# A mixture-of-experts stage that takes both groups of 512 tokens through each weight chunk

**Profiler page.** How to read it: one execution, slowest core, us unless ns; L and a number is a source line. 1 busy time by engine, 2 the same in 40 slices (tenths; PEclk the granted TensorE clock), 3 DMA queues, 4 the chain that set the end, 5 groups by cost and what they waited for, 6 DMA issues and landing times. The chain is left out here.

```text
span 4291.8 us, 41358 instructions
## 1 busy us (share of the span) xinstructions
PE 3554.7 (83%) x13568; PEld 1899.8 (44%) x13568; DVE 2219.3 (52%) x3664; ACT 1385.0 (32%) x1710; POOL 1617.9 (38%) x1602
## 2 busy tenths in 40 slices
PE   6997699999798899849999987877977754976976
PEld 5775533333376733323333325665323222433444
DVE  3222566656344455456555534756655654554543
ACT  1010145555312145503444442120442421331332
POOL 1111000000000000007788857664734756777750
PEclk9998789999898999978999997988988866997987
DMA  4444412220232322244333314442534436122110
GB/s 147 146 126 140 130 38 45 45 45 18 77 136 100 106 56 49 50 127 91 84 81 75 74 33 157 147 169 94 122 91 101 109 105 173 54 72 81 55 55 13
DMA packets 385640, 388.25 MB, mean 90 GB/s; under 512 B 241297, under 2 KB 248529, under 8 KB 385121
## 3 DMA queue, kind: packets, MB, share of 16 engines
q1 hardware_dynamic: 316512, 243.73, 20.9%
q0 software_dynamic: 55168, 136.70, 11.2%
q10 hardware_dynamic: 13824, 6.17, 0.6%
HBM read 285.49 MB, written 100.96 MB: 90 GB/s over the span
## 5 line engine op out<-in xcount | busy, mean ns | idle before, releaser
L964 DVE TENSOR_REDUCE cross_mx<-cross_ps_a 128x1 f32<-128x512 f32 x1024 | 659.7, 686 | 421.6 <-PE cross_ps_a L859 417.4
L560 POOL DMA_INDIRECT late_rows<-table,late_idx x640 | 653.8, 1022 | 278.0 <-issue 194.1
L936 ACT ACTIVATE cross_p<-cross_ps_b 128x1024 f32<-128x1024 f32 x512 | 524.4, 1024 | 533.1 <-PE cross_ps_b L883 530.0
L869 PE MATMUL cross_ps_o<-cross_p,cross_v 128*33 128x512 f32 x2048 | 548.3, 614 | 0.3
L1444 POOL IOTA pos_pos_i<- 128x320 int32 x2 | 1.7, 864 | 1313.0 <-POOLq L86 1313.0
L859 PE MATMUL cross_ps_a<-cross_kst,cross_qst 96*128 96x512 f32 x1024 | 372.8, 442 | 91.6 <-DVE cross_oT L1011 54.2
L883 PE MATMUL cross_ps_b<-cross_qst,cross_kst 97*128 97x512 f32 x1024 | 376.4, 449 | 4.8 <-PE cross_ps_o L869 4.8
L505 POOL DMA_INDIRECT cross_rows<-table,cross_idx x320 | 303.3, 948 | 197.6 <-DMA cross_idx<-idx 96.5
L171 PE MATMUL moe_m<-moe_wh,moe_xh 128*128 128x512 f32 x640 | 267.1, 417 | 85.7 <-DVE moe_lo L1325 31.0
L883 PEld LDWEIGHTS cross_ps_b<-cross_qst,cross_kst 97*128 97x128 f32 x1024 | 155.9, 191 | 394.4 <-issue 391.5
L859 PEld LDWEIGHTS cross_ps_a<-cross_kst,cross_qst 96*128 96x128 f32 x1024 | 203.9, 199 | 216.3 <-DVE cross_mx L964 117.2
(11 more groups left out here) (480 smaller groups left out, 5752.3 us busy)
## 6 DMA issues: line engine op xcount, KB each, us to landing
moe_raw<-in_L_ffn_W_experts SPq DMA_DIRECT2D x32, 1024.0 KB, 5.6
table<-ctx_kv POOLq DMA_DIRECT2D x32, 512.0 KB, 8.5
cross_kst<-k_hi SPq DMA_DIRECT2D x64, 256.0 KB, 4.9
moe_raw<-in_L_ffn_W_qkv SPq DMA_DIRECT2D x12, 1024.0 KB, 6.5
late_rows<-table,late_idx POOLq DMA_INDIRECT x640
v<-ctx_vo POOLq DMA_DIRECT2D x8, 1056.0 KB, 8.9
cross_v<-v SPq DMA_DIRECT2D x32, 264.0 KB, 6.4
ctx_x<-in_ctxT SPq DMA_DIRECT2D x8, 1024.0 KB, 5.5
```

The source lines that it names most:

```text
L560: pool.indirect_dma_start(self.rows[u][:, s, :], None, self.table.rearrange("(n a) -> n a", a=1), bass.IndirectOffsetOnAxis(self.idx[u][:, ...
L869: mm = pe.matmul(ps_o[u % 2][64 * i:64 * i + V1, :], v[u][:, s if KT == 1 else 2 * s + i, :], p[s % PR][:, i * HALF:(i + 1) * HALF], start ...
L936: act.activation(p[s % PR][:, :], ps_b[s % 2][:, :], ACT.Exp, scale=SCALE).then_inc(exp_done[s % 2], 1)
L964: dve.tensor_reduce(mx[:, a, i:i + 1], ps_a[i][:, :], X, ALU.max).then_inc(a_free[i], 1)
```

**Timings so far.**

| what | value |
|---|---|
| median of 3 runs | 4279.17 us (4277.47 to 4282.1) |
| profiled execution | 4293.47 us, span 4291.8 us |
| TensorE (PE) busy | 3554.7 us, 83% |
| VectorE (DVE) busy | 2219.3 us, 52% |
| ScalarE (ACT) busy | 1385.0 us, 32% |
| GpSimd (POOL) busy | 1617.9 us, 38% |
| DMA | 388.25 MB, mean 90 GB/s |

**Task.**

```python
x = x + _L0_xattn_ref(_layernorm(x), ctx_1024, ...)          # ends in  attn @ Wo.T + bo
# _L0_ffn_ref, on x = _layernorm(x):
qkv = (x @ W_qkv + b_qkv).reshape(B, S, 3, H, hd)
...
gate = softmax(x @ W_gate + b_gate)
top_g, top_i = jax.lax.top_k(gate, 2)
combine = jnp.sum(jax.nn.one_hot(top_i, E) * top_g[..., None], axis=2)
expert_out = jnp.einsum('bsd,edf->bsef', x, W_experts) + b_experts
moe_out = jnp.einsum('bsef,bse->bsf', expert_out, combine)
```

**Modification.** The loop over groups is gone. Activations, accumulators and gates exist for both groups at once; each weight chunk is loaded and split once, and used for group 0 and then group 1. There is one raw buffer in place of two. For v, the expert biases and the experts, the second group's outputs go to the four banks tb. The order is wo0, wo1, q0, k0, q1, k1, v0, v1 and then every expert for both groups. q and k are evicted and stored by tiles of 128 features, each with its own semaphore, and the six sampling halves have new places.

```diff
+    EXPERTS = [f"e{e}" for e in range(E0)]
+    M_USES = ["wo0", "wo1", "q0", "k0", "q1", "k1", "v0", "be0"] + [e + "_0" for e in EXPERTS]
+    TURNS = ["ao0", "ao1", "ln0", "ln1"]
+    SECOND = ["v1", "be1"] + [e + "_1" for e in EXPERTS]
+    T_USES = [["ao0", "ao1", "ln0", "gate0", "ln1", "gate1", "comb0"] + SECOND, TURNS + ["comb1"] + SECOND,
+              TURNS + SECOND, TURNS + SECOND]
+    m_use = M_USES.index
+    t_use = lambda c, name: T_USES[c].index(name)
...
+        raw = t.sb("raw", [P, C, D])
...
+        dsem, hi_done, lo_done, vo_done = t.sem("dve_steps"), t.sem("hi_done"), t.sem("lo_done"), t.sem("vo_done")
+        ln_done, lg_done, ex_done, comb_done, combT_done, out_done = (
+            t.sem(n) for n in ("ln_done", "lg_done", "ex_done", "comb_done", "combT_done", "out_done"))
+        hl_out, v_out, x_out = t.sems("hl_out", 4), t.sems("v_out", 4), t.sem("x_out")
+        SCORES_AT = {"q1": 0, "be1": 1, "e1_1": 2, "e4_0": 3, "e6_1": 4, "e7_1": 5}
+        OUTPUT_AT = {"k1": 0, "e0_0": 1, "e2_0": 2, "e4_1": 3, "e7_0": 4, "end": 5}
...
+                if n > 0:
+                    sp.wait_ge(lo_split, n)
+                sp.dma_start(raw[:, :, :], chunks[n].rearrange("(c p) n -> p c n", p=P)).then_inc(raw_in, 16)
...
+            def store_qk(i):
+                g, kind = QK[i]
+                for o in range(C):
+                    sp.wait_ge(lo_done, i * C + o + 1)
+                    for src, dst in ((hi, (q_hi, k_hi)[kind]), (lo, (q_lo, k_lo)[kind])):
+                        sp.dma_start(dst.rearrange("(g c p) t -> g p c t", c=C, p=P)[G0 + g, :, o, :].bitcast(F32),
+                                     src[:, o, :].bitcast(F32)).then_inc(hl_out[o], 16)
...
+            sp.dma_start(ao[0][:, :, :], as_[:, tiles_of(0), :]).then_inc(ao_in[0], 16)
             load_chunk(0)
+            sp.dma_start(ao[1][:, :, :], as_[:, tiles_of(1), :]).then_inc(ao_in[1], 16)
+            sp.dma_start(rows[:, 0, :], row_of(bo, D)).then_inc(w_in, 16)
+            for g in range(NG):
+                sp.dma_start(acc[g][:, :, :], xs[:, tiles_of(g), :]).then_inc(x_in[g], 16)
+            load_chunk(1)
...
+            load_chunk(2)
+            load_chunk(3)
+            store_qk(0)
+            store_qk(1)
+            store_qk(2)
+            load_chunk(4)
+            store_qk(3)
+            load_chunk(5)
+            store_v(0)
+            store_v(1)
+            for n in range(6, KS):
+                load_chunk(n)
...
+            def chunk(w, g, name, weights_left):
+                pe.wait_ge(lo_split, w + 1)
+                wk = lambda c, r: (wh[w % 2][:, c, r], wl[w % 2][:, c, r])
+                xk = lambda c, r: (xh[g][:, c, r], xl[g][:, c, r])
+                left, right = (wk, xk) if weights_left else (xk, wk)
+                for o in range(4):
+                    if name in M_USES:
+                        out, full = m[o], m_full[o]
+                        pe.wait_ge(m_free[o], m_use(name) + 1)
+                    else:
+                        out, full = tb[o], t_full[o]
+                        pe.wait_ge(t_out[o], t_use(o, name) + 1)
+                    product(pe, out[:, :], lambda c: left(c, slice(o * P, (o + 1) * P)),
+                            lambda c: right(c, slice(0, D)), C).then_inc(full, 1)
...
+            for g in range(NG):
+                pe.wait_ge(ao_in[g], 16)
+                turn(ao[g], f"ao{g}")
+            turned("ao0")
+            chunk(0, 0, "wo0", False)
+            turned("ao1")
+            chunk(0, 1, "wo1", False)
+            pe.wait_ge(ln_done, 1)
+            turn(ln[0], "ln0")
+            turned("ln0")
+            chunk(1, 0, "q0", True)
+            pe.wait_ge(w_in, 16 * 6)
+            gate(0)
+            pe.wait_ge(ln_done, 2)
+            turn(ln[1], "ln1")
+            chunk(2, 0, "k0", True)
+            turned("ln1")
+            chunk(1, 1, "q1", True)
+            gate(1)
+            chunk(2, 1, "k1", True)
+            chunk(3, 0, "v0", False)
+            for g in range(NG):
...
+            chunk(3, 1, "v1", False)
+            for g in range(NG):
...
+            for e in range(E0):
+                for g in range(NG):
+                    chunk(4 + e, g, f"e{e}_{g}", False)
...
+            free = None
+            if n >= 2:
+                kind, name = LAST[n - 2]
+                free = (m_full[3], m_use(name) + 1) if kind == "m" else (t_full[3], t_use(3, name) + 1)
+            split(act, dve, raw[:, :, :], wh[n % 2][:, :, :], wl[n % 2][:, :, :], (raw_in, 16 * (n + 1)), free,
+                  (hi_split, n + 1), lo_split)
...
+            def high_parts(name, g):
+                for c in range(C):
+                    act.wait_ge(t_full[c], t_use(c, name) + 1)
+                    act.copy(xh[g][:, c, :], tb[c][:, :]).then_inc(xh_done, 1)
+            def whole(name, g):
+                if g > 0:
+                    act.wait_ge(t_full[0], t_use(0, f"gate{g - 1}") + 1)
+                for c in range(C):
+                    act.copy(xT[:, c, :], tb[c][:, :]).then_inc(xT_done, 1)
+            def qk(i):
+                g, kind = QK[i]
+                name = "qk"[kind] + str(g)
+                for o in range(C):
+                    if i > 0:
+                        act.wait_ge(hl_out[o], 32 * i)
+                    act.wait_ge(m_full[o], m_use(name) + 1)
+                    act.activation(hi[:, o, :], m[o][:, :], ACT.Identity,
+                                   bias=qk_c[:, kind * C + o:kind * C + o + 1]).then_inc(hi_done, 1)
...
+            split_chunk(act, None, 0)
+            high_parts("ao0", 0)
+            high_parts("ao1", 1)
+            split_chunk(act, None, 1)
+            act.wait_ge(m_full[3], m_use("wo0") + 1)
+            high_parts("ln0", 0)
+            whole("ln0", 0)
+            split_chunk(act, None, 2)
+            act.wait_ge(w_in, 16 * 6)
+            qk(0)
+            act.wait_ge(m_full[3], m_use("wo1") + 1)
+            high_parts("ln1", 1)
+            whole("ln1", 1)
+            gate(0)
+            qk(1)
+            qk(2)
+            sample("q1")
+            split_chunk(act, None, 3)
+            gate(1)
+            qk(3)
...
+            def qk(i):
+                g, kind = QK[i]
+                name = "qk"[kind] + str(g)
+                for o in range(C):
+                    dve.wait_ge(hi_done, i * C + o + 1)
+                    dve.scalar_tensor_tensor(out=lo[:, o, :], in0=m[o][:, :], scalar=qk_c[:, kind * C + o:kind * C + o + 1],
+                                             in1=hi[:, o, :].bitcast(F32), op0=ALU.add, op1=ALU.subtract).then_inc(m_free[o], 1)
+                    dve.wait_ge(m_free[o], m_use(name) + 2)
+                    dve.sem_inc(lo_done, 1)
...
+            def banks(name):
+                return [(m[n], m_full[n], m_free[n], m_use(name)) if name in M_USES else
+                        (tb[n], t_full[n], t_out[n], t_use(n, name)) for n in range(TT)]
+            def values(g):
+                for n, (out, full, free, use) in enumerate(banks(f"v{g}")):
+                    if g > 0:
+                        dve.wait_ge(v_out[n], 16 * g)
+                    dve.wait_ge(full, use + 1)
+                    dve.tensor_tensor(vo[:, n, :, 0:HD], out[:, :].rearrange("p (h d) -> p h d", h=H),
+                                      rows[:, 1, :].rearrange("p (h d) -> p h d", h=H), ALU.add).then_inc(free, 1)
+                    dve.wait_ge(free, use + 2)
+                    dve.sem_inc(vo_done, 1)
...
+            low_parts("ao0", 0, 0)
+            low_parts("ao1", 1, C)
+            dve.wait_ge(w_in, 16)
+            for g in range(NG):
+                dve.wait_ge(x_in[g], 16)
+                for n in range(TT):
+                    steps.did(dve.tensor_tensor(acc[g][:, n, :], acc[g][:, n, :], rows[:, 0, :], ALU.add))
+            steps.settle()
+            split_chunk(None, dve, 1)
+            attended(0)
+            normalize(0)
+            attended(1)
+            low_parts("ln0", 0, 2 * C)
+            split_chunk(None, dve, 2)
+            normalize(1)
             dve.wait_ge(w_in, 16 * 6)
...
+            qk(0)
+            gate(0)
+            low_parts("ln1", 1, 3 * C)
+            choose(0)
+            qk(1)
+            qk(2)
+            sample("q1")
+            split_chunk(None, dve, 3)
+            gate(1)
+            choose(1)
+            qk(3)
+            sample("k1")
+            split_chunk(None, dve, 4)
+            values(0)
+            values(1)
+            split_chunk(None, dve, 5)
+            biases(0)
+            biases(1)
+            sample("be1")
+            for e in range(E0):
+                for g in range(NG):
+                    expert(e, g)
+                    if g == 1 and e < E0 - 2:
+                        split_chunk(None, dve, 6 + e)
+                    sample(f"e{e}_{g}")
+            sample("end")
```

(175 more changed lines are left out.)

101 lines of the change are left out of this document (4 added, 97 removed).

**Outcome.** Run time went down by 2.4%.

The changed kernel takes 4176.81 us (median, 4173.3 to 4180.09), against 4280.64 us of the kernel before on the same chip: a ratio of 0.9758 (95% interval 0.9741 to 0.9775), 104 us less.

The account below looks back on a forecast made before the run. TensorE was taken to bound the first mixture stage and GpSimd's gathers the second. Gains of 33 and 53 us sum to 86 us, less a few for unseen waits: 4197 us, range 4165 to 4245.

Parts of the forecast that it names:

- The first stage's 33 us: First mixture stage: net gain of 33 us from TensorE's gaps removed, with its run of matmuls the same before and after.
- 30 us of waits for the norms and the evictions of k: First mixture stage: TensorE's two layer norm waits, 16.5 us, and two waits for k's eviction, 13.8 us, would be covered.
- 5 us for a new wait: First mixture stage: the new order makes TensorE wait once more, some 5 us, for the first group's transposed inputs.
- the slow matmuls after each gap: First mixture stage: about 8 us more gained, an estimate, as slow matmuls behind the covered gaps go.
- The second stage's 53 us: Second mixture stage: ends at 2937 us against 2989.6 us, a gain of 53 us, with the gathers as floor.
- six halves of gathers with one wait: Second mixture stage: six halves of gathers at 53.7 us each take 322 us, plus 15 us for one wait left.
- the last landing, scores and output: Second mixture stage: 25 us added behind the gathers for the last rows' landing, scores and output.
- The floor: Second mixture stage: GpSimd's gathers bound it, to 2897 us before added terms; TensorE's own work would end near 2905 us.
- Halved loads and splits "off the path": First mixture stage: TensorE sets the end, so halving the chunk loads and splits gains nothing there; no size given.
- The case against it: Both mixture stages: single hi and lo hold three evictions each, 86 us; full banks cost another 16 us: 4295 us.

**Why the prediction was right, and where a term was too small.**

I forecast 4197 us, 4165 to 4245; the kernel took 4176.8 us. Of the 20 us between, 16 us are the first stage's gain, which I had too small.

**The cause.** The change made the kernel 104 us faster mainly because TensorE now has the second group's work to do in places where it waited for VectorE. In the first mixture stage (375.8 us before, 326.6 us after) its waits fell from 54.7 to 19.0 us, and its same 1308 matmuls were busy 13.6 us less: 49.3 us, against 49.2 us of the stage. With the same loads, splits and banks, but the two layer norms put back in TensorE's way, this stage took 347.2 us and the kernel 4212.6 us. That shows the cause for the layer norms. The 13.8 us of waits for the evictions of k went with two changes at once, the new order and q and k stored by tiles; which of them did it, no run tells apart.

**The first stage's 33 us were too few: 49.2 us.** The mechanism was as forecast; the term was mis-sized in both parts, the waits and the slow matmuls behind them. I took 30 us of waits for the norms and the evictions of k, and charged 5 us for a new wait. The waits fell by 35.7 us: the new wait, 4.3 us for the low parts of the first group's normed inputs, stands in place of similar ones ahead of the gate and of the second group, 7.2 us, that I did not count. Nor did I count that the wait for the low parts ahead of the first product falls from 7.6 to 4.2 us, with the second group's transposes put into it. And I put the slow matmuls after each gap at 8 us, without a row for it; TensorE's busy time fell by 13.6 us. In the kernel before, the first product begins after a wait of 7.58 us:

```profile
1138.41 0.79 PE L171 MATMUL moe_m<-moe_wh,moe_xh 128*128 128x512 f32 x1 [7.58 <-DVE moe_xl L1282]
```

Right after it, and later in the same chunk, the windows read (stretch, length, then busy time and count of PE, PEld, DVE, ACT and POOL, granted clock, DMA share, GB/s):

```profile
1138.40:1144.00 5.60, 5.59 (x13) 4.45 (x14) 3.99 (x4) 1.51 (x1) 0.00 (x0) 0.50 0.32 99
1146.00:1152.00 6.00, 6.00 (x28) 4.92 (x27) 1.38 (x2) 0.00 (x0) 0.00 (x0) 1.00 0.11 44
```

TensorE is busy throughout both, but it gets through 13 matmuls in 5.6 us at a granted clock of 0.50, the lower of its two levels (1.2 of 2.4 GHz), and through 28 in 6.0 us at 1.00. The mean granted clock of the stage rose from 0.89 to 0.94 with the waits gone. The gate's 64 small matmuls alone, which used to come right after a wait, fell from 12.1 to 7.3 us.

**The second stage's 53 us were right: 53.0 us.** I had the stage after the change end with the gathers that GpSimd makes for the second layer's sampling, and it does: TensorE ends at 2841 us, the last half's rows arrive 20 us later, and the next stage starts 47 us after TensorE's last matmul. The terms came close: six halves of gathers with one wait took 340 us (I had 322 and 15), and the last landing, scores and output 19 us (I had 25). That the misses cancel to a tenth of a microsecond is luck. With a third of the sampling left out of the changed kernel, this stage fell from 380.5 to 341.4 us and ended 7 us behind TensorE. The floor was not there before, though: TensorE ended that stage, with 96.4 us of waits, 29.9 us of them for banks that VectorE could not empty while it sampled. After the change it waits 27.8 us there. With the sampling moved to earlier places in the old kernel, the sampling was done 51 us before the stage's end and the time stayed the same, 4276.1 against 4278.1 us, and 25.8 of the 29.9 us of waits for banks stayed too; with a third of the sampling left out of the old kernel, its stage lost 17.8 us against 39.1 us after. So the change took 92.5 us off TensorE's part of the stage, and the gathers' chain kept 39.5 us of that. Why the waits for banks went is settled only in part: in the changed kernel 5.5 us of them came back with the four added banks taken away, and none with the halved splits taken back; with both undone at once it was not run.

**Halved loads and splits "off the path": right in the first stage, not in the second.** With every chunk loaded and split again for the second group, the first stage stayed at 326.5 us and the second grew by 12.7 us, to 4191.9 us in all (4176.8 us without). The way is through GpSimd: its gathers there were busy 18.4 us longer, 17.3 us of it in those that began while VectorE split a chunk. Of the 22 gathers in the second stage before the change that began within a split, 21 ended 0.81 to 0.83 us after it; the other had begun 0.04 us into the split and took 0.94 us. From the timeline of the kernel before (start and length in us, engine, line, operation), two of VectorE's splits:

```profile
2619.29 2.29 DVE L163 TENSOR_TENSOR moe_wl<-moe_raw,moe_wh 128x2048 fp32r<-128x2048 f32 x1 [1.17 <-ACT moe_wh L159]
...
2640.64 2.29 DVE L163 TENSOR_TENSOR moe_wl<-moe_raw,moe_wh 128x2048 fp32r<-128x2048 f32 x1 [1.04 <-ACT moe_wh L159]
```

and the gathers that began within them:

```profile
2619.11 0.95 POOL L505 DMA_INDIRECT moe_rows<-table,moe_idx  x1 [0.30 <-issue]
2620.36 2.04 POOL L505 DMA_INDIRECT moe_rows<-table,moe_idx  x1 [0.30 <-issue]
...
2641.67 2.08 POOL L505 DMA_INDIRECT moe_rows<-table,moe_idx  x1 [0.31 <-issue]
```

Both end 0.82 us after the split (2622.40 against 2621.58, 2643.75 against 2642.93), and take 2.04 and 2.08 us in place of 0.95; the gather that had begun 0.18 us ahead of the first split was not held. The Trainium skill's page "SBUF — State Buffer", section "Who interferes with whom", has a VectorE instruction with two SBUF inputs contend with a GpSimd instruction that reads SBUF, the second to issue being blocked until the first finishes. The trace agrees: the split reads two SBUF tiles, and the gather, which takes its indices from SBUF and is the second to start, is 1.1 us late. The same section of the Trainium skill tells of a probe in which `tensor_tensor` was not seen to stall a DMA. The gathers here, which GpSimd issues as DMAs, were held. That it goes by the number of SBUF inputs fits the sampling's own steps, a product of two SBUF tiles and the sum over one:

```profile
2723.49 1.49 DVE L642 TENSOR_TENSOR moe_prod<-moe_rows,moe_qp 128x1280 f32<-128x1280 f32 x1
2724.31 1.49 POOL L505 DMA_INDIRECT moe_rows<-table,moe_idx  x1 [0.30 <-issue]
2725.02 1.49 DVE L644 TENSOR_REDUCE moe_s<-moe_prod 128x40 f32<-128x1280 f32 x1
2726.11 0.95 POOL L505 DMA_INDIRECT moe_rows<-table,moe_idx  x1 [0.30 <-issue]
```

All 13 gathers that began within such a product in that stage ended 0.81 to 0.83 us after it, and the 19 that began within such a sum took 0.94 or 0.95 us. What in the gather is held, the reading of its indices or something else, no run here shows.

**The case against it did not come.** I had held that hi and lo, single buffers used four times in a row, might hold three evictions in a stage for a store's 14.4 us. After the change ScalarE's evictions of q and k wait for no store in either stage; here too, storing by tiles and the new order were not tried apart. The four more banks count for little: with the second group back in the first four, the kernel took 4182.7 us.

**What to carry to other kernels.**

Work through two independent groups of data in turn and the waits of one can be filled with products of the other; count the waits of the limiting engine in the stage, and add the slow matmuls behind each of them, which were worth more than a quarter of the first stage's gain here. Then ask what ends the stage next: a chain on another engine, such as the gathers, may keep a good part of what the limiting engine gives back. Shorter waits of an engine, as of GpSimd with the sampling moved, are worth nothing until that engine is the one that ends the stage.

**What was not expected of the hardware.**

Weight splits on VectorE cost GpSimd's gathers time: twelve more of them in a stage made 240 gathers 18.4 us longer (255.1 to 273.5 us), 1.5 us for each split, though the two engines share neither data nor a semaphore in it. VectorE's sums over one SBUF tile in the sampling did not lengthen the gathers that began within them (0.94 or 0.95 us).
